# A decoder layer on one core: first state-space chain by channel halves, second half of the convolution on GpSimd, weight clip as a sign, output normalisations put last

### What is the reference?

```python
x = layernorm(x + attn(x, w_qkv, w_out))          # causal over the 4 leading positions
# state-space layer over the context, gated by x
xc = causal_depthwise_conv4(in_proj_w @ ctx) ; u = silu(xc + conv_b)     # (4, 256 channels, 256 steps)
dt_lo, B, C = split(x_proj_w @ u) ; delta = softplus(dt_proj_w @ dt_lo + dt_proj_b)
# for each of 16 states n and each step t:
state = state * exp(delta * A[:, n]) + (delta * u) * B[n]
y    += state * C[n]
x = layernorm(x + (y + D * u) * silu(x))
# quantised feed-forward: weights to -1, 0, 1; tokens to 8 bit integers
wq = clip(round(w / mean|w|), -1, 1) ; xq = round(x / s)
x = layernorm(x + qlinear(silu(qlinear(x, w_gate)) * qlinear(x, w_up), w_down))
```

### Which lines change?

- First chain: the tap of each channel half for c = 0 stays on ScalarE and VectorE; SiLU, `x_proj`, `du`, the first injection and the first two scans go by channel halves. ScalarE writes one output with the C rows and `dt_lo` together (`rows_out`), and the copy of keys and values of tile 0 comes after `decays(0)`.
- Block c = 1: ScalarE copies the projection to `raw`; GpSimd makes the four taps, two of them at once and two after `du`, with all the adds. ScalarE's SiLU of c = 1, inside unit 2, waits for it.
- The raw feed-forward weights are loaded after the first four C rows.
- The clip of the rounded weights on GpSimd is gone; ScalarE writes `Sign(w - MAGIC)`.
- The last attention position: products in three pieces at units 16, 17, 18 (before two, at 18 and 19), weighting at 22 and 23 (before 23 and 24), its projection one unit earlier.
- Output: GpSimd normalises tiles 0 to 3 (before 0 to 2); VectorE normalises tiles 4 to 7 after the last `settle` (before, in between).

```diff
+                if i == RING - 1:
+                    for k, w in enumerate((wgate, wup, wdown)):
+                        sp.dma_start(wraw[:, k, :], w).then_inc(s_wraw[k], 16)
...
# ScalarE
-            tap(0, 1)
-            tap(1, 1)
             link(act.activation(spare[:, 0:1], mhalf[:, 0:1], ACT.Silu))
-            act.wait_ge(s_conv, 6)
-            act.activation(u[:, :, cols(0)], conv[:, :, cols(0)], ACT.Silu).then_inc(s_u, 1)
+            for h in range(HALF):
+                act.wait_ge(s_conv, 3 * h + 3)
+                act.activation(u[:, h, cols(0)], conv[:, h, cols(0)], ACT.Silu).then_inc(s_u, 1)
+                if h == 0:
+                    for k in range(HALF):
+                        act.wait_ge(s_xin, 3 + k)
+                        act.activation(raw[:, k, :], xin(k, 1), ACT.Copy).then_inc(s_raw, 1)
             act.activation(spare[:, 1:2], mhalf[:, 0:1], ACT.Softplus)
-            key_value_out(0, p_t[:, cols(1)])
-            dt_out(0, p_t[:, cols(0)])
+            rows_out(0, p_t[:, cols(0)])
             high_out(0, p_t[:, cols(0)])
...
             decays(0)
-            act.wait_ge(s_split, 1)
-            rows_out(0, p_t[:, cols(0)])
+            key_value_out(0, p_t[:, cols(1)])
...
                 if i == 2:
                     qkv_out(2)
-                    act.wait_ge(s_conv, 12)
+                    act.wait_ge(s_conv1, DC - 1)
                     act.activation(u[:, :, cols(1)], conv[:, :, cols(1)], ACT.Silu).then_inc(s_u, 1)
...
             def weight_out(i):
-                act.wait_ge(s_wclip, i + 1)
-                act.activation(wq[:, i, :], wraw[:, i, :], ACT.Identity, bias=nmagic[:]).then_inc(s_wq, 1)
+                act.wait_ge(s_wround, i + 1)
+                act.activation(wq[:, i, :], wraw[:, i, :], ACT.Sign, bias=nmagic[:]).then_inc(s_wq, 1)
...
# GpSimd
+            pool.wait_ge(s_par, 16)
+            for j in range(DC):
+                w = DC - 1 - j
+                if j == 2:
+                    pool.wait_ge(s_du0, 2)
+                for h in range(HALF):
+                    if j == 0:
+                        pool.wait_ge(s_raw, h + 1)
+                        ins = pool.tensor_scalar(conv[:, h, cols(1)], raw[:, h, :], par_sb[:, h, w:w + 1],
+                                                 par_sb[:, h, DC:DC + 1], ALU.mult, ALU.add)
+                    else:
+                        ins = pool.tensor_scalar(taps[:, h, :], raw[:, h, :], par_sb[:, h, w:w + 1], 1.0, ALU.mult,
+                                                 ALU.mult)
+                link(ins)
+                if j >= 1:
+                    acc = halves(conv[:, :, cols(1)])[:, :, :, j:]
+                    pool.tensor_tensor(acc, acc, halves(taps)[:, :, :, 0:S - j], ALU.add).then_inc(s_conv1, 1)
+                    pool.wait_ge(s_conv1, j)
...
-                if i in (15, 16, 17):
-                    weight_clip(i - 15)
-                if i == 18:
-                    pool.wait_ge(s_qkp_sb, 4)
+                if i == 16:
+                    pool.wait_ge(s_qkp_sb, 3)
                     pool.wait_ge(s_ot, 2)
                     query_keys(3, 0, 2, 0)
-                if i == 19:
+                if i == 17:
+                    query_keys(3, 2, 1, 2)
+                if i == 18:
                     pool.wait_ge(s_ot, 3)
-                    query_keys(3, 2, 2, 2)
+                    query_keys(3, 3, 1, 3)
...
-                if t >= POOL_TILES:
+                if t >= pool_tiles:
                     return
...
# VectorE
+            def first(h):
+                dve.wait_ge(s_du0, 2)
+                dve.wait_ge(s_brep, 1)
+                ins = dve.tensor_tensor(inj(0)[:, cols(h)], du[:, h, cols(0)], p_r, ALU.mult)
...
+                return dve.tensor_tensor_scan(state[:, 0, cols(h)], decay[:, 0, h].rearrange("p b s -> p (b s)"),
+                                              inj(0)[:, cols(h)], 0.0, ALU.mult, ALU.add)
...
             rates()
-            inject(0)
-            scan(0)
+            first(0)
+            first(1).then_inc(s_scan, 1)
             inject(1)
+            second(0)
+            inject(2)
+            second(1).then_inc(s_scan, 1)
...
             for t in range(NT - 3, NT):
-                normalise(t - 2)
                 settle(t)
-            normalise(NT - 2)
-            normalise(NT - 1)
+            for t in range(pool_tiles, NT):
+                normalise(t)
```

More of the change, by code:

```diff
@@ L35 @@
 CSLOTS = 3
-VSLOT = (0, 0, 2, 0)
 def build(nc, xt, x, wqkv, wo, ctxt, inp, par, xproj, dtproj, wgate, wup, wdown, out):
@@ L74, in build @@
         xproj_sb = sb("xproj_sb", [P, HALF, PARTS * BC + DR])
-        dtproj_sb = sb("dtproj_sb", [DR, DI])
+        dtproj_sb = sb("dtproj_sb", [BC + DR, DI])
         wraw = sb("wraw", [P, 3, 2048])
@@ L125, in build @@
         mid = prod[0:PARTS * BC, 2, 0:E].bitcast(BF16)
-        c_rows = ctx_sb[BC:2 * BC, :]
-        dt_lo = ctx_sb[0:DR, :]
+        c_rows = ctx_sb[0:BC, :]
+        dt_lo = ctx_sb[BC:BC + DR, :]
+        raw = prod[:, 4:6, :]
+        taps = prod[:, 0:2, :]
         ot_sb = xt_sb
@@ L154, in build @@
             sem, ["s_out", "s_const", "s_pick", "s_sel", "s_masked", "s_dve", "s_act", "s_pool"])
-        s_xin, s_tap, s_conv, s_u, s_qkv, s_qkv_sb, s_qkp, s_qkp_sb, s_xdbl, s_dtlo = map(
-            sem, ["s_xin", "s_tap", "s_conv", "s_u", "s_qkv", "s_qkv_sb", "s_qkp", "s_qkp_sb", "s_xdbl", "s_dtlo"])
+        s_xin, s_tap, s_conv, s_raw, s_conv1, s_dec0, s_u, s_qkv, s_qkv_sb, s_qkp, s_qkp_sb, s_xdbl = map(
+            sem, ["s_xin", "s_tap", "s_conv", "s_raw", "s_conv1", "s_dec0", "s_u", "s_qkv", "s_qkv_sb", "s_qkp", "s_qkp_sb", "s_xdbl"])
         s_high, s_rest, s_mid, s_low, s_crows, s_bcd0, s_bcd1 = map(
@@ L164, in build @@
             sem, ["s_ot", "s_ot_sb", "s_oproj", "s_res1", "s_var", "s_rstd", "s_nmr1", "s_x1", "s_sz"])
-        s_wabs, s_wtot, s_wscale, s_winv, s_wround, s_wclip, s_wq = map(
-            sem, ["s_wabs", "s_wtot", "s_wscale", "s_winv", "s_wround", "s_wclip", "s_wq"])
+        s_wabs, s_wtot, s_wscale, s_winv, s_wround, s_wq = map(
+            sem, ["s_wabs", "s_wtot", "s_wscale", "s_winv", "s_wround", "s_wq"])
         s_brep, s_dbu, s_decay, s_scan, s_cs, s_cs_dve, s_sum = map(
@@ L187, in inj @@
             return p_b[:, (i % 2) * 2 * BANK:(i % 2 + 1) * 2 * BANK]
+        vslot = (0, 0, 3, 0)
+        pool_tiles = 4
         def pair(p):
@@ L205, in _ @@
             sp.dma_start(xproj_sb[:], xproj).then_inc(s_proj, 16)
-            sp.dma_start(dtproj_sb[:], dtproj).then_inc(s_proj, 16)
+            sp.dma_start(dtproj_sb[BC:BC + DR], dtproj).then_inc(s_proj, 16)
             sp.dma_start(xt_sb[:, :, cols(1)], xt[:, :, cols(1)]).then_inc(s_xt1, 16)
@@ L209, in _ @@
             sp.dma_start(x_sb[:], x).then_inc(s_x, 16)
-            for i, w in enumerate((wgate, wup, wdown)):
-                sp.dma_start(wraw[:, i, :], w).then_inc(s_wraw[i], 16)
             def c_rows_out(c):
@@ L275, in x_proj @@
                 for h in range(HALF):
+                    pe.wait_ge(s_u, h + 1 if c == 0 else 3)
                     mm = pe.matmul(dst, xproj_sb[:, h, :], u[:, h, cols(c)], start=(h == 0), stop=(h == 1))
@@ L279, in dt_proj @@
             def dt_proj(h, c, dst):
-                pe.matmul(dst, dtproj_sb[:, h * P:(h + 1) * P], dt_lo[:, cols(c)], start=True,
+                pe.matmul(dst, dtproj_sb[BC:BC + DR, h * P:(h + 1) * P], dt_lo[:, cols(c)], start=True,
                           stop=True).then_inc(s_dt, 1)
@@ L292, in _ @@
             pe.wait_ge(s_proj, 32)
-            pe.wait_ge(s_u, 1)
             x_proj(0, p_x4)
-            pe.wait_ge(s_dtlo, 1)
+            pe.wait_ge(s_crows, 1)
             pe.wait_ge(s_conv, 6)
@@ L306, in _ @@
             pe.wait_ge(s_low, 1)
-            pe.wait_ge(s_conv, 12)
+            pe.wait_ge(s_raw, 2)
             b_row(0)
@@ L342, in turn_o @@
                             mm = pe.matmul(p_x[:, e * 2 * P + tt * P:e * 2 * P + (tt + 1) * P],
-                                           prod[:, VSLOT[l] + m, tt * E + e * P:tt * E + (e + 1) * P], ident[:],
+                                           prod[:, vslot[l] + m, tt * E + e * P:tt * E + (e + 1) * P], ident[:],
                                            start=(m == 0), stop=(m == l))
@@ L407, in _ @@
                 if j == 4:
-                    pe.wait_ge(s_u, 2)
                     pe.wait_ge(s_ot_sb, 1)
@@ L465, in _ @@
                     d_u(1)
-                if j == 26:
+                if j == 25:
                     pe.wait_ge(s_x2, 2)
                     turn_o(3, (0,))
+                if j == 26:
+                    turn_o(3, (1,))
                 if j == 27:
-                    turn_o(3, (1,))
-                if j == 28:
                     out_proj(3)
@@ L596, in value_out, with rows_out @@
                 act.activation(qkv[:, t, BANK:3 * E], p_x[:, 0:E], ACT.Copy).then_inc(s_qkp_sb, 1)
-            def dt_out(c, src):
```

(126 more changed lines are left out.)

6 lines of the change are left out of this document (1 added, 5 removed).

### Where does the old version spend its time?

How to read it: one execution, slowest core, us unless ns; L and a number is a source line. 1 busy time by engine, 2 the same in 40 slices (tenths; PEclk the granted TensorE clock), 3 DMA queues, 4 the chain that set the end, 5 groups by cost and what they waited for, 6 DMA issues and landing times.

```text
span 197.6 us, 2045 instructions
## 1 busy us (share of the span) xinstructions
PE 158.9 (80%) x605; PEld 82.9 (42%) x605; DVE 176.5 (89%) x202; ACT 148.4 (75%) x225; POOL 136.7 (69%) x134
## 2 busy tenths in 40 slices
PE   7876889999998749969696786579999873979760
PEld 7222345443356324435453242176544432545540
DVE  1598989988999999989999999969999898889993
ACT  6598998468999424999999298762988279789740
POOL 7000059756799698998999999994798254188833
PEclk9999999999999978999999699969999995799996
DMA  5999263131211221211121131122100000001112
GB/s 151 341 418 425 109 210 108 56 97 59 58 60 53 89 71 32 76 56 53 53 53 53 56 94 63 53 67 96 55 0 2 0 0 0 3 0 39 41 50 86
DMA packets 7978, 16.71 MB, mean 85 GB/s; under 512 B 1016, under 2 KB 2304, under 8 KB 7456
## 3 DMA queue, kind: packets, MB, share of 16 engines
q1 hardware_dynamic: 7968, 16.59, 24.7%
HBM read 15.47 MB, written 1.11 MB: 84 GB/s over the span
## 4 chain that ended last, share of the span: by engine, by line
PE 26%; DVE 26%; POOL 24%; issue 12%; ACT 10%; POOLq 0%; DVEq 0%; ACTq 0%
POOL cs L927 12%; PE p_y L322 10%; DVE state L1131 7%; DVE cs L1275 3%; POOL wraw L934 3%; PE p_g L342 3%; ACT decay L650 3%; DVE p_b L1123 3%; DVE hmax L1280 2%; POOL prod L904 2%; DVE delta L1099 2%; POOL prod L910 2%; PE p_b L241 2%; PE p_g L377 2%; DVE decay L1296 2%
## 5 line engine op out<-in xcount | busy, mean ns | idle before, releaser
L927 POOL TENSOR_TENSOR cs<-state,c_ring 128x1024 f32<-128x1024 f32 (+1 forms) x32 | 74.8, 2343 | 35.3 <-DMA c_ring<-bc_dram 22.0
L1131 DVE TENSOR_TENSOR_SCAN state<-decay,p_b 128x1024 f32<-128x1024 f32 x32 | 72.8, 2279 | 1.0 <-ACT decay L650 0.9
L322 PE MATMUL p_y<-cs,ident 128*128 128x512 f32 x128 | 62.9, 617 | 1.6 <-DVE y L1182 1.6
L650 ACT ACTIVATE decay<-delta,a_neg 128x510 f32<-128x510 f32 x64 | 42.3, 711 | 5.1 <-DVE state L1131 5.0
L1123 DVE TENSOR_TENSOR p_b<-du,p_g 128x1024 f32<-128x1024 f32 x32 | 39.1, 1223 | 4.7 <-PE p_g L303 3.3
L322 PEld LDWEIGHTS p_y<-cs,ident 128*128 128x128 f32 x128 | 25.0, 197 | 22.4 <-issue 18.1
L303 PE MATMUL p_g<-bc,sel 96*128 96x512 bf16 x32 | 12.5, 391 | 11.3 <-DVE p_b L1123 10.3
L342 PE MATMUL p_g<-ident,prod 128*128 128x128 f32 x72 | 10.8, 311 | 3.2 <-POOL prod L910 2.3
L342 PEld LDWEIGHTS p_g<-ident,prod 128*128 128x128 f32 x72 | 10.2, 222 | 6.6 <-issue 4.0
L1042 POOL TENSOR_SCALAR wraw<-state 128x1024 bf16<-128x1024 f32 x7 | 7.3, 1046 | 7.3 <-ACT state L831 7.3
L303 PEld LDWEIGHTS p_g<-bc,sel 96*128 96x128 bf16 x32 | 3.2, 99 | 21.9 <-DVE p_b L1123 18.7
(11 more groups left out here) (181 smaller groups left out, 277.7 us busy)
## 6 DMA issues: line engine op xcount, KB each, us to landing
c_ring<-bc_dram SPq DMA_DIRECT2D x32, 256.0 KB, 3.2
xt_sb<-xt SPq DMA_DIRECT2D x2, 512.0 KB, 6.7
x_sb<-x SPq DMA_DIRECT2D x1, 1024.0 KB, 8.7
wraw<-wgate SPq DMA_DIRECT2D x1, 1024.0 KB, 10.7
wraw<-wup SPq DMA_DIRECT2D x1, 1024.0 KB, 12.7
wraw<-wdown SPq DMA_DIRECT2D x1, 1024.0 KB, 14.6
out<-decay SPq DMA_DIRECT2D x8, 128.0 KB, 1.9
wqkv_sb<-wqkv SPq DMA_DIRECT2D x1, 768.0 KB, 5.9
```

What stands on the lines that cost most here:

```text
L322: mm = pe.matmul(p_y[:, cols(h)], ident[:], cs[:, i % CSLOTS, cols(h)], start=(n == 0), stop=(n == DS - 1))
L650: ins = act.activation(decay[:, k, h, :, 1:S], delta[:, h, cols(c)].rearrange("p (b s) -> p b s", b=2)[:, :, 1:S], ACT.Exp, scale=a_neg[:, ...
L927: pool.tensor_tensor(cs[:, k, 0:n * BANK].rearrange("p (h t) -> p h t", h=n), state[:, b, 0:n * BANK].rearrange("p (h t) -> p h t", h=n), ...
L1131: dve.tensor_tensor_scan(state[:, i % STATES, :], decay[:, i % 2].rearrange("p h b s -> p (h b s)"), inj(i), 0.0, ALU.mult, ALU.add).then_ ...
```

### What were the times without the change?

| | value |
|---|---|
| time, median of 3 | 199.06 us (197.49 to 199.13) |
| the profiled execution | 199.68 us, its span 197.6 us |
| busy: TensorE (PE) / VectorE (DVE) | 158.9 / 176.5 us |
| busy: ScalarE (ACT) / GpSimd (POOL) | 148.4 / 136.7 us |
| GpSimd, state times C | 32 x 2.34 us |
| VectorE, scan / injection of one unit | 2.28 / 1.22 us |
| VectorE, one tile normalised at the end | 0.38 to 0.41 us |
| first state times C | starts at 26.97 us |
| last attention weighting on GpSimd | ends at 129.5 us |

### What happened to the run time?

Slower: a run takes 1.6% more time than it did.

The changed kernel takes 201.92 us (median of 4, 200.83 to 202.2) where the kernel before took 198.88 us in the same comparison (median of 4): ratio 1.0163, 95% interval [1.0109, 1.0217]. It is slower, by 1.6%.

What follows compares the result with a forecast made beforehand. The prediction took latency to bound the first chain, VectorE (busy 53.3 of 55.4 us) the stretch to 130 us, and TensorE the time after; 0 - 1.7 - 0.3 - 0.6 = -2.6 us gave 196.5 us, range 192.5 to 205.

Steps and rivals of the forecast that it cites:

- three gains: Clips 1.7 us, last attention position 0.3 us and output 0.6 us; the first chain counted as 0.
- the last attention position: Attention's last position one unit earlier: some 0.3 us gained, since TensorE is full after 130 us.
- The clips: 5.7 us of clips leave GpSimd; of VectorE's 2.1 us idle between 74.6 and 130 us, 1.7 us are won.
- The taps on GpSimd: Block 1's convolution on GpSimd: about 1.2 us a tap, ending near 28.7 us, 1.7 us after the SiLU ran before.
- strongest way to a slower kernel: GpSimd's scalar taps cost per column, 2.4 us each; convolution ends near 38 us, time about 206 us.
- The wait of the second block's SiLU for the taps: ScalarE's SiLU of block 1, at 27.05 us before, now waits for eight taps and three adds on GpSimd.
- The first chain: Start of the kernel: scan 0 ends about 1.1 us sooner, used up by the later convolution; net 0.
- The output: At the end, one normalisation (0.4 us) leaves VectorE and three more fill a wait: 0.6 us gained.

### Why was the prediction wrong?

The forecast was 196.5 us, within 192.5 to 205, with three gains and nothing lost. The time is 201.9 us, inside the range but on the other side of the kernel before.

**The step that failed: the last attention position.** The prediction gave its earlier places a gain of 0.3 us, because TensorE is full after 130 us and would start its work sooner. It read TensorE's load and not its order. **The main cause of the slower kernel is that TensorE's transposes of the last attention position stand one unit earlier, ahead of the B row that VectorE needs next, and wait there for a weighting that GpSimd has not finished.** With TensorE's and ScalarE's part of this alone in the kernel before, the time went from 198.68 to 204.59 us. With the same places put back in the changed kernel, it went from 201.92 to 198.45 us. The traces show how: a unit of VectorE is 3.5 us long, GpSimd's signal came only 1.2 us earlier, and TensorE waited for 3.41 us, which became 1.99 and 1.10 us of waiting on VectorE. The Trainium skill, "TensorE: Matmul & The Clock Gate", section "Step-by-step: what each phase is for", says that TensorE may pull weight loads ahead but keeps its matmuls in program order. The trace agrees: the B row ran at 130.98 us, after the transposes, though with the places put back it could run at 126.16 us.

Part of the price is the clock that follows the wait. In all four traces with the earlier places TensorE idled for 3.41 to 5.78 us, and then the transposes took 2.67 to 3.76 us, the B row 0.63 and `sum_state` 2.69 to 2.75. At full clock they take 2.02, 0.38 and 1.88 us. By these rows about 1.7 of the 3.09 us that VectorE waited in the changed kernel are the clock (estimate). After the shorter idle time of the kernel before it went either way: with 2.29 us its transposes took 3.65 us, and with the clips alone removed, after 2.28 us, they took 2.02.

**The clips.** The prediction turned 5.7 us of work taken from GpSimd into 1.7 us, by VectorE's idle time between 74.6 and 130 us. With the clips alone removed the ratio was 1.0001 [0.9964, 1.0037]. The idle time was not spent waiting for GpSimd: scans 19 to 25 take 26.0 us with the clips and without. The chain of waits ran over GpSimd because it was followed back from the last weighting, for which TensorE waited; it does not say that VectorE waited for GpSimd. Nor did the weighting come earlier without the clips, since GpSimd took up the state of unit 22, ahead of it in its list, within 0.2 us of the end of that scan with the clips and without.

With TensorE's and ScalarE's places put back, the stretch from scan 25 to scan 30 fell from 20.88 us in the kernel before to 18.91. By the traces, 1.6 us of that are the slower clock in the trace of before, and 0.3 are the weighting one place earlier in GpSimd's list. In time, that kernel and the one before cannot be told apart (0.9947 [0.989, 1.0004]).

**The taps on GpSimd.** The prediction sized the tap at 1.2 us; it is 0.68 us with one scalar and 0.77 us with two. The excess of the 256-column row (1.23 us) does not come with every per-partition scalar. The prediction's strongest way to a slower kernel, 2.4 us a tap and about 206 us, did not happen, so the slower time came without its mechanism. The wait of the second block's SiLU for the taps was not there at all: the convolution ended at 26.76 us, and the SiLU started at 27.75, right behind its table load. The three other traces with the new first chain show the same order. The load itself began 0.69 us later than before, and ScalarE had waited 0.35 and 0.27 us for TensorE's attention projections just ahead of it.

**The first chain.** It was to bring the first scan 1.1 us forward and brought 0.15 in the two traces first compared; over four traces of each chain there is no gain (23.33 to 24.09 us new, 22.59 to 23.62 old). `dt_proj` did start 1.08 us earlier (14.81 against 15.89 us). Then VectorE's cast of the split, 0.42 us before, took 1.17 us, beside GpSimd's first add. Timeline of the changed kernel, VectorE:

```profile
16.13 1.17 DVE L1123 CAST prod<-prod 96x512 bf16<-96x512 f32 x1
```

GpSimd's add starts at 14.68 us and ends at 17.01, and the cast ends at 17.30. With TensorE's places put back the cast took 1.03 us and again ended 0.29 us after the add (16.88 and 17.17). With those places put back and matmuls without use in TensorE's gaps as well, it took 1.08 us and ended 0.27 us after the add. With only the matmuls without use put in, the add was over at 15.61 us, before the cast began, and the cast took 0.42 us. The Trainium skill, "SBUF — State Buffer", section "Who interferes with whom", says that a cast in a two-port mode and a GpSimd instruction share a pair of ports and that whichever starts second is blocked until the first is done; by that rule the traces agree, in three casts out of three that began beside an add.

By the scan of unit 9 the new chain stands at 59.6 to 59.9 us in its four traces and the old one at 58.2 to 59.2 us in its four, so it loses about 1 us there instead of breaking even. Between units 0 and 9 the loss goes with the clock in the new chain: it took 36.41 and 36.33 us for it where the granted clock was 0.61 and 0.65 at 20 to 25 us, and 35.66 us in the two kernels with matmuls without use, where it was 1.00 and 0.98. The old chain took 35.6 us in all four of its traces, at granted clocks of 0.69 to 1.00 there, so the clock alone does not explain the loss. As a time the loss is not shown: with the first chain put back, the kernel took 201.76 us, against 201.92, and the intervals of the two ratios overlap.

**The output.** Forecast at 0.6 us, and right: from the first residual to the end of the span it is 8.43 us against 9.01, 0.58 us less.

In the profiled executions the sum is +1.13 us up to unit 25, +1.25 from there to unit 30, +0.70 in the feed-forward part and -0.58 at the output: +2.50 us. The +1.25 understates the cause, since the trace of before lost 1.6 us to the clock in that stretch. Of the +0.70 I only know that some matmuls there ran at the lower clock (0.80 granted from 170 to 180 us, against 0.97 before); what sets it was not tried.

### What carries over to other kernels?

When work is moved to an earlier place in the list of an engine that runs in order, ask for each signal it waits on when that signal comes in time, not in units, and what stands behind it in the list. If the signal moves less than the place does, the difference becomes a wait for everything behind, and a consumer without slack pays it. And work taken from a busy engine is worth only what some other engine was seen waiting for: read the idle time and its releaser, not the engine's share of the chain.

### What did the runs show that I had not expected?

- On GpSimd a 512-column multiply with a per-partition scalar took 0.68 us, while a 256-column subtract and multiply with two such scalars took 1.22 us in the same execution. Why was not tried.
- A VectorE cast of 96x512 was held to 1.03 to 1.17 us beside a GpSimd add, instead of 0.42 us.
- After nearly the same idle time of TensorE (2.29 and 2.28 us) the same 16 transposes took 3.65 us in one trace and 2.02 us in another.
- The same first chain, without an edit, ended its first scan at 22.59 to 23.62 us in four kernels; differences below 1 us in one trace against another say nothing on their own.
